# Row maxima of the cross and window attentions brought into the scores by transfers instead of matrix products

**Profile.** The page is one execution under the profiler, slowest core; times in us unless marked ns, Lnnn a source line. Parts: engine busy times, 40 slices in busy tenths (PEclk is TensorE's granted clock), DMA queues, the critical chain, the costliest instruction groups (busy, mean ns, idle before and its releaser), DMA issues.

```text
span 1253.8 us, 23967 instructions
## 1 busy us (share of the span) xinstructions
PE 1045.1 (83%) x7988; PEld 460.4 (37%) x7988; DVE 913.9 (73%) x3561; ACT 749.3 (60%) x1363; POOL 185.0 (15%) x380
## 2 busy tenths in 40 slices
PE   4689999999988888865566666799889999988996
PEld 2313233322334456543232424345422222224544
DVE  3498888878255566888989898566688999965632
ACT  2037667776867666743224242467748877878772
POOL 2000000000011111123333332211100000011100
PEclk9569999999989888976658777799979999999997
DMA  9631313130221243511010010212421221203200
GB/s 234 216 102 34 106 60 101 50 104 19 68 68 37 75 139 119 178 61 52 8 59 18 9 48 14 71 60 92 137 68 52 86 76 37 77 18 101 61 9 17
DMA packets 82788, 92.16 MB, mean 74 GB/s; under 512 B 5676, under 2 KB 73451, under 8 KB 82411
## 3 DMA queue, kind: packets, MB, share of 16 engines
q1 hardware_dynamic: 79899, 86.86, 22.1%
q10 hardware_dynamic: 2768, 3.78, 1.4%
HBM read 55.94 MB, written 38.19 MB: 75 GB/s over the span
## 4 chain that ended last, share of the span: by engine, by line
PE 57%; DVE 26%; ACT 4%; issue 4%; POOL 4%; SPq 3%; DMA 2%; POOLq 0%; ACTq 0%; DVEq 0%
PE o_bank L514 13%; PE d_bank L428 7%; PE a_bank L489 5%; DVE V L1011 4%; PE a_bank L475 3%; DVE TK L1047 3%; PE d_bank L639 3%; DVE TK L1042 3%; PE a_bank L617 3%; PE d_bank L524 3%; DVE V L1032 3%; ACT P L786 2%; DVE V8B L1037 2%; DVE XN L1114 2%; PE a_bank L595 2%
## 5 line engine op out<-in xcount | busy, mean ns | idle before, releaser
L786 ACT ACTIVATE P<-a_bank 128x512 f32<-128x512 f32 (+1 forms) x832 | 448.5, 598 | 245.6 <-PE a_bank L494 85.7
L1008 DVE CUSTOM_DVE_ANT_0 JUNK<-d_bank,SHARE 128x512 bf16<-128x512 f32 x256 | 163.8, 686 | 35.0 <-PE d_bank L428 28.3
L428 PE MATMUL d_bank<-KS,QS 64*128 64x512 bf16 x512 | 145.7, 408 | 34.0 <-DVE V L1011 16.7
L1011 DVE TENSOR_REDUCE V<-d_bank 128x1 f32<-128x512 f32 x256 | 159.6, 683 | 13.0 <-PE d_bank L428 12.4
L514 PE MATMUL o_bank<-P,V 128*9 128x512 f32 (+1 forms) x1536 | 154.2, 499 | 0.2 <-ACT OTS L801 0.2
L1369 POOL CAST MP<-V 128x16 bf16<-128x16 f32 x112 | 32.2, 288 | 681.2 <-DVE V L1008 220.5
L1017 DVE TENSOR_REDUCE V<-d_bank 128x4 f32<-128x308 f32 x192 | 82.4, 472 | 65.4 <-PE d_bank L437 64.7
L475 PE MATMUL a_bank<-QS,KS 64*128 64x512 bf16 x512 | 118.0, 382 | 2.8 <-ACT P L786 2.3
L794 ACT ACTIVATE MTS<-a_bank 128x512 bf16<-128x512 bf16 x112 | 67.5, 603 | 69.8 <-PE a_bank L446 69.6
L428 PEld LDWEIGHTS d_bank<-KS,QS 64*128 64x128 bf16 x512 | 35.7, 93 | 181.3 <-DVE V L1011 68.9
L801 ACT ACTIVATE OTS<-o_bank 128x512 f32<-128x512 f32 x112 | 67.8, 605 | 49.8 <-PE o_bank L514 48.2
(11 more groups left out here) (151 smaller groups left out, 1671.9 us busy)
## 6 DMA issues: line engine op xcount, KB each, us to landing
QS<-q_scr SPq DMA_DIRECT2D x112, 256.0 KB, 3.2
q_scr<-PARTS SPq DMA_DIRECT2D x28, 384.0 KB, 2.5
KS<-k_scr SPq DMA_DIRECT2D x32, 256.0 KB, 3.5
q_scr<-PARTS SPq DMA_DIRECT2D x28, 256.0 KB, 3.0
KS<-kw_scr SPq DMA_DIRECT2D x16, 256.0 KB, 4.2
q_scr<-PARTS SPq DMA_DIRECT2D x28, 128.0 KB, 3.3
k_scr<-PARTS SPq DMA_DIRECT2D x8, 384.0 KB, 3.0
W<-in_wts SPq DMA_DIRECT2D x1, 2560.0 KB, 13.3
```

The costliest lines, as they stand in the source:

```text
L428: mm = pe.matmul(o[:, :], query_of(n, h)[:, qt * PT:qt * PT + PT], key_of(n, h), start=True, stop=True)
L786: act.activation(P[0:KP, i % 2, h, :], a_bank[t % 4][0:KP, :], ACT_EXP, scale=SCALE).then_inc(a_drained, 1)
L1008: mm = dve.tensor_tensor_reduce(JUNK[:, c % 2, :], ps[:, :], MASKN[:, qt, :], 1.0, LOW, ALU.add, ALU.max, o)
L1011: mm = dve.tensor_reduce(o, ps[:, :], AX.X, ALU.max)
```

**Timings so far.**

| what | value |
|---|---|
| time, median of 3 runs (lowest to highest) | 1259.64 us (1256.04 to 1261.8) |
| the profiled execution's own time | 1255.58 us |
| its span | 1253.8 us |
| TensorE busy | 1045.1 us (83%) |
| VectorE busy | 913.9 us (73%) |
| ScalarE busy | 749.3 us (60%) |
| GpSimd busy | 185.0 us (15%) |
| granted clock of TensorE, mean of the span | 0.887 |

**Reference program.**

```python
def _attn(q, k, v, mask):
    scale = 1.0 / np.sqrt(HD)
    s = jnp.einsum('bqhd,bkhd->bhqk', q, k) * scale
    s = jnp.where(mask, s, jnp.finfo(s.dtype).min)
    a = jax.nn.softmax(s, axis=-1)
    return jnp.einsum('bhqk,bkhd->bqhd', a, v)
...
x = x + g_msa * self_out
...
x = x + g_x * cross
...
x = _L0_xcond_ref(x, cond_1024, ctx_1024, ...)   # self with mask, cross with mask, MLP
x = _L1_xcond_ref(x, cond_1024, ctx_1024, ...)   # windows of 64, cross of the 16 largest, MLP
x = _L2_xcond_ref(x, ctx_1024, cond_1024, ...)   # cross
x = _L3_xcond_ref(x, cond_1024, ctx_1024, ...)   # self, cross, MLP
```

**Patch.** The attentions that have a "rows" flag (all but the cross that keeps the 16 largest) now all write their maxima into the spare rows of the queries. For 64 items of the cross and window stages the products of MTS and MINUS are gone, and four transfers per item from MTS to QS come in on SyncE's queue. The first scores of these items, their loads and the turn of their maxima are each one slot earlier than before. The semaphore of the split maxima is kept per buffer.

```diff
--- before.py
+++ after.py
@@ -100,6 +100,8 @@
     a["KP"] = LC if a["kind"] == CROSS else PT
     a["CM"] = NT * G if a["kind"] == SELF else 4
 
+    a["rows"] = not a.get("topk")
+
 N = ITEMS * len(ATTS)
 NQ = 6
 TOPK0 = ITEMS * 3
@@ -111,7 +113,7 @@
 
 
 
-M_SLOT = [n - (2 if full(n) else 3) for n in range(N)]
+M_SLOT = [n - (2 if full(n) else 4 if ATTS[n // ITEMS]["rows"] else 3) for n in range(N)]
 
 
 def att(n):
@@ -138,7 +140,7 @@
 
 
 LOADED = [buffer_total(n, lambda m: 16 if att(m)["kind"] == CROSS else 32) for n in range(N)]
-MAX_ROWS = [buffer_total(n, lambda m: 64 if att(m)["KT"] > 1 else 0) for n in range(N)]
+MAX_ROWS = [buffer_total(n, lambda m: 64 if att(m)["rows"] else 0) for n in range(N)]
 
 
 
@@ -196,7 +198,7 @@
 def chunks(n, r, half):
 
     out = []
-    for m in (n + 2, n + 3):
+    for m in (n + 2, n + 3, n + 4):
         if 0 <= m < N and M_SLOT[m] == n:
             if full(m):
                 out += [(m, 4 * r + 2 * half), (m, 4 * r + 2 * half + 1)]
@@ -219,11 +221,11 @@
 
 def max_turn(n, r, half):
 
-    if r == 0 and half == 1 and full(n + 1):
-        return n + 1
-    if r == 1 and half == 0 and 0 <= n + 2 < N and not full(n + 2):
-        return n + 2
-    return None
+    if r == 0 and half == 1:
+        return [n + 1] if full(n + 1) else []
+    if r == 1 and half == 0:
+        return [m for m in (n + 2, n + 3) if 0 <= m < N and not full(m) and M_SLOT[m] + 1 == n]
+    return []
 
 
 def since(eng, sem, count):
@@ -369,8 +371,8 @@
         loaded = [sem(f"loaded{b}") for b in range(NQ)]
         max_rows = [sem(f"max_rows{b}") for b in range(NQ)]
         parts_written = [sem(f"parts_written{b}") for b in range(4)]
-        max_split, rest_marked, top_found, top_marked = (
-            sem(n) for n in ("max_split", "rest_marked", "top_found", "top_marked"))
+        max_split = [sem(f"max_split{b}") for b in range(4)]
+        rest_marked, top_found, top_marked = (sem(n) for n in ("rest_marked", "top_found", "top_marked"))
         pv_done, ot_copied, o_inverted = sem("pv_done"), sem("ot_copied"), sem("o_inverted")
         stats_ready, rstd_ready, ctx_rstd = sem("stats_ready"), sem("rstd_ready"), sem("ctx_rstd")
         xn_ready, q_roped, roped_part1, rest1, part2, part3 = (
@@ -439,7 +441,7 @@
                 mm.then_inc(d_filled, 1)
 
             def turn_max(n):
-                pe.wait_ge(max_split, n + 1)
+                pe.wait_ge(max_split[n % 4], n // 4 + 1)
                 i = a_new(("max", n))
                 since(pe, a_drained, i - 3)
                 for qt in range(NT):
@@ -452,7 +454,7 @@
                 kind, KP = a["kind"], a["KP"]
                 masked, topk = a.get("mask") and kind == SELF, a.get("topk")
                 if kt == 0 and pr == 0:
-                    if kind == SELF:
+                    if a["rows"]:
                         pe.wait_ge(max_rows[n % NQ], MAX_ROWS[n])
                     else:
                         pe.wait_ge(a_drained, A_OF["max", n] + 1)
@@ -468,9 +470,12 @@
                         for t in range(NT):
                             w = slice(t * PT, t * PT + PT)
                             mm = pe.matmul(o[:, w], key_of(n, h)[:, w], query_of(n, h)[:, w],
-                                           start=(t == 0), stop=False)
+                                           start=True, stop=True)
+                        mm.then_inc(a_filled, 1)
                     elif kind == CROSS:
-                        mm = pe.matmul(o, key_of(n, h), query_of(n, h), start=True, stop=False)
+                        mm = pe.matmul(o, key_of(n, h), query_of(n, h), start=True, stop=not topk)
+                        if not topk:
+                            mm.then_inc(a_filled, 1)
                     else:
                         mm = pe.matmul(o, key_of(n, h)[:, kt * PT:kt * PT + PT], query_of(n, h), start=True,
                                        stop=not masked)
@@ -478,11 +483,9 @@
                             mm.then_inc(a_filled, 1)
                 for e in range(E2):
                     o = a_bank[(i + e) % 4][0:KP, :]
-                    if kind != SELF:
+                    if topk:
                         rows = slice(e * HALF64, e * HALF64 + HALF64)
-                        mm = pe.matmul(o, MINUS[rows, pr, 0:KP], MTS[rows, n % 4, :], start=False, stop=not topk)
-                        if not topk:
-                            mm.then_inc(a_filled, 1)
+                        pe.matmul(o, MINUS[rows, pr, 0:KP], MTS[rows, n % 4, :], start=False, stop=False)
                 for e in range(E2):
                     o = a_bank[(i + e) % 4][0:KP, :]
                     if masked:
@@ -532,8 +535,7 @@
                     t_scores(m, kt, pr)
                 if half and (r == 1 if not full(n) else True) and 0 <= n < N:
                     pv(n, r if full(n) else 0)
-                m = max_turn(n, r, half)
-                if m is not None:
+                for m in max_turn(n, r, half):
                     turn_max(m)
                 if half and r == 3 and 0 <= n < N and not full(n):
                     turn_out(n)
@@ -788,7 +790,7 @@
 
             def copy_max(n):
                 i = a_next(("max", n))
-                if n >= 4 and att(n - 4)["KT"] > 1:
+                if n >= 4 and att(n - 4)["rows"]:
                     act.wait_ge(max_rows[(n - 4) % NQ], MAX_ROWS[n - 4])
                 act.wait_ge(a_filled, i + 1)
                 act.activation(MTS[:, n % 4, :], a_bank[i % 4][:, :].bitcast(bf16)[:, 0:L], ACT.Copy
@@ -991,7 +992,7 @@
                 a, u = att(n), n % 4
                 kind = a["kind"]
                 if c == 0:
-                    since(dve, max_split, n - 3)
+                    since(dve, max_split[n % 4], n // 4)
                 if a.get("topk"):
                     top16(n, c)
                     return
@@ -1367,13 +1368,13 @@
                 parts = MP[:, u, :, :].rearrange("p t (e x) -> p t e x", e=E2)[:, :, :, 0:2 * E2
                                                                                ].rearrange("p t e (r s) -> p s t r e", s=2)
                 link(pool.tensor_copy(parts[:, 0], mx))
-                pool.tensor_tensor(parts[:, 1], mx, parts[:, 0], ALU.subtract).then_inc(max_split, 1)
+                pool.tensor_tensor(parts[:, 1], mx, parts[:, 0], ALU.subtract).then_inc(max_split[u], 1)
 
             def slot(n, r):
                 if r == 0 and 0 <= n + 2 < N and att(n + 2).get("topk"):
                     mark(n + 2, 3)
                     split(n + 2)
-                for m in (n + 2, n + 3):
+                for m in (n + 2, n + 3, n + 4):
                     if 0 <= m < N and M_SLOT[m] == n:
                         if not att(m).get("topk"):
                             if r == 3:
@@ -1507,11 +1508,13 @@
 
             for q in range(Q_FIRST, Q_LAST):
                 n, r = divmod(q, 4)
-                for m in (n + 3, n + 4):
+                for m in (n + 3, n + 4, n + 5):
                     if r == 0 and 0 <= m < N and M_SLOT[m] - 1 == n:
                         load(m)
-                if r == 1 and full(n + 1):
-                    max_to_q(n + 1)
+                for half in range(2):
+                    for m in max_turn(n, r, half):
+                        if att(m)["rows"]:
+                            max_to_q(m)
                 setup(q)
                 job(q)
             for s in range(B):
```

**After the run.** The kernel now needs 0.78% more time.

The kernel became slower: 1266.15 us (median of 9 runs, 1264.7 to 1267.21) against 1256.75 us (9 runs, 1253.06 to 1262.45) in the same sitting, a ratio of 1.0078 with a 95% interval of 1.0059 to 1.0097, or about 9.8 us. The profiled execution has a span of 1264.5 us against 1253.8.

What follows compares the result with a forecast made beforehand. TensorE was taken to set most of the pace where the change acts. 17 us gained from products less 5.5 us of new load stalls gave 11.5 us, 1259.6 to 1248 us, 8 times in 10 between 1232 and 1267.

Steps and rivals of the forecast that it cites:

- The gain of 17 us from the products: Cross and window stages: removing 128 pairs of MTS and MINUS products returns their chain shares, 10.3, 4.7 and 2 us.
- an assumed 2 us: Stretch from 810 to 915 us: products' share taken as 2 us, below 3.4%, since ScalarE and the normalization chain lead.
- The earlier slots: Scores, loads and turns one slot earlier: counted as giving the maxima over a slot to land, with no cost.
- The cost of the transfers on SyncE's queue: Four transfers per item, 2.25 us of issue, put loads behind the maxima's copy: 5 to 6 us of stalls, mostly window stage.
- The 4.87 us: Window stage: landing time of a load issued late at 512.03, against 4.2 us as a rule.
- the predicted mechanism: SyncE's in-order queue: each load stands behind the previous maxima's copy and transfers, stalling TensorE; 5 to 6 us in all.
- The other side, about 1272 us: Loads stall TensorE 1 us on half of 64 items, four window loads slip a slot: 29 us loss; slower, chance 0.17.

**Why the prediction was wrong.**

The forecast was a gain, and the kernel became slower by 0.78%. The main cause: the change pays for moving the maxima with an earlier schedule (6.3 us measured alone, a ratio of 1.0050) and with transfers that hold up writes and loads in SyncE's queue (about 5.6 us, the step from 1.0033 without the transfers to 1.0078 with them), and the products that it takes away gave back next to nothing (0.9997 of before when only they were left out, and about 2 us, the step from 1.0050 to 1.0033, when the slots were already moved). Items are numbered here from 0 to 111, 16 to each of the seven stages.

**The gain of 17 us from the products: this step failed.** The prediction took the products' share of the chain of waits in three cross and window stretches (5.0%, 4.3% and an assumed 2 us) as the time that removing them returns. The share itself was read well: the chain of before holds 10.2, 4.8 and 3.3 us of them there. With the products left out alone (the maxima then are not subtracted, and the exponent is taken of a thousandth of the score) the kernel took 1256.61 us against 1255.48 (ratio 0.9997, interval 0.9977 to 1.0017). Two things stand in place of the 17 us.

First, a share of the chain says who was last, and not by how much. In four stretches where the mean granted clock was the same in both kernels, the chain gives the removed products 1.7, 6.3, 2.6 and 3.0 us (items 62 to 72, 12 to 31, 101 to 109 and 31 to 38), and 1.7, 2.9, 1.2 and 0.1 us came back: 5.9 of 13.6. What paced the rest was not isolated.

Second, the granted clock fell in places where it had been full. In four kernels without the products it is 0.79 between items 98 and 101, in the last cross stage, and in the three that have them, or zero products in their place, 1.00; the stretch takes 16.2 us against 14.0 before. (In three more kernels without them, with the first cross items put back to their old slots, it is 0.91 there, and 0.84 or 0.85 just ahead of it, between items 95 and 99.) With the products left out alone, items 74 to 77 fell from 1.00 to 0.78 too (13.0 to 15.5 us). These are means of the two levels, 2.4 and 1.2 GHz, over the stretch. By the Trainium skill (TensorE: Matmul & The Clock Gate, Part 1) the lower level is the default and activity releases it; the stretch between items 98 and 101 agrees, in which TensorE with 127 recorded products for 143 had the lower clock and the time of three items grew by 2.2 us. With the products left out alone the clock also rose in two places, from 0.73 to 0.83 between items 60 and 63 and from 0.83 to 1.00 at item 110, where 2.6 and 1.2 us were gained. The prediction had no term for the clock.

**The earlier slots: a term that the prediction left out.** It saw that scores, loads and turns move one slot earlier, and counted that only as slack for the maxima. With the products kept, no transfers added and only those slots moved, the kernel took 1263.44 us against 1255.48. At the start of each cross stage that follows a self stage or the cross of the 16 largest, one cross item more is scored in a slot that has no room: at item 12 TensorE had been busy 14.30 of 14.30 us; the extra scores brought it 0.8 us of work and 1.4 us of waiting until VectorE had freed a bank, and the slot grew to 16.60. The same kernel loses at items 61, 92 and 93 too, 7.4 us in all; of the 2.1 us at item 61 only 0.5 were left when the products were gone as well. With the first four items of those stages put back (products gone, transfers added), these slots took their old times (14.30 at item 12). That run was slower still, 1268.44 us, since two items then shared a slot of the cross stage and TensorE waited 2.62 us for VectorE there: the scores have to go somewhere, and of the four schedules tried only the old one had a free place.

**The cost of the transfers on SyncE's queue: the size was right, the place was not, and the mechanism only in part.** The prediction gave 5 to 6 us to loads that come late behind the copy of the maxima, most of it in the window stage. No sum stood behind that figure, so that it fits is in part luck. The 4.87 us that it read from the chain for a window load were the transfer's own time; TensorE stood 1.1 us for that load. Without the transfers, the rest as after, the ratio falls from 1.0078 to 1.0033, about 5.6 us, and TensorE's waits for loads fall from 8.3 to 2.9 us (2.5 in the kernel before). Only 1.7 us of their growth over before lies in the window stage, whose items took 127.3 us for 127.0. Nearly all of the time is lost in the cross stage behind the cross of the 16 largest, at items 71 to 73, 5.7 us by the traces. What came late there was first a write: the projected queries were ready at 866.00, their write stood until 869.92 behind the copy and four transfers (2.4 us of issue), the load that needs them was issued at 873.70, and TensorE waited 2.44 us and then ran at a lower clock. With only the order of the queue changed, writes ahead of transfers, the write left 0.03 us after its data were ready, item 72 lost nothing, and the kernel took 1262.89 us (ratio 1.0052). In that run the predicted mechanism itself shows at the next item: its load left at 878.02, right behind four transfers, and TensorE waited 2.12 us.

**The other side, about 1272 us, was named for the wrong reason.** It was to come from loads stalling half the items and growing by a slot at four samples. TensorE waited for loads five times, for three times before, and 5.8 us longer in all; the slots did the rest.

What stays open: why the clock falls at items 79 to 81 (0.82 in after; 0.91 before and with the slots moved alone), where zero products did not bring it back (0.83), and how much of the measured 9.8 us is clock. Each kernel was traced in one execution, so the place of a single fall may differ in others; the mean clock of all runs is 0.876 to 0.880 after, 0.885 to 0.896 before. No run put the whole loss back.

**What to carry to other kernels.**

Work that an engine does on the chain of waits is worth what the next wait behind it leaves, so a saving of a few hundred nanoseconds per item needs a look at the runner-up in the same stretch, and at the granted clock before and after. The price of such a saving is often paid in the schedule: when work is moved earlier to hide a new latency, look first at the slots at the edges of the stages, where it can land in a slot that has no room. And on a queue that issues in program order, put what others wait for (a write that a load needs) ahead of what has slack, and above all ahead of anything that itself waits.

**What the runs showed of the hardware.**

A matrix engine that has less to do can end at the same time because its clock falls: between items 98 and 101 it was granted 1.00 in the three kernels that had the products, real or zero, and 0.79 in four that lacked them, and the lesser work took 2.2 us longer than before. Tiny transfers of 2 KB cost 0.56 us of issue each on SyncE's queue, so that four of them held back everything behind them by 2.4 us. By the Trainium skill (DMA: Bandwidth & Descriptors, Rules for kernel authors) spreading transfers over several issuing engines saves the sequencer's issue time and no bandwidth. No run here moved them to another engine; the changed order shows that issue order, and not bandwidth, was the cost at this place.
